# Stacks of the first head chunk built on TensorE by table products, and the group maximum split in two on GpSimd, in an eight-core two-layer cross-attention kernel

## The chip, the cores and the metric

One Trainium2 chip, all eight of its cores. Each core works on one of eight batch elements and never talks to the others. The metric is the device time of one launch in microseconds (us), that of the slowest core. TensorE is written PE, VectorE DVE, ScalarE ACT, GpSimd POOL, and SP is the engine that only issues transfers (DMA).

## The reference

Two cross-attention layers in sequence over the same context, 16 heads of 16 channels, for each batch element 512 query rows and 1024 context rows of 256 channels:

```
# layer 0: x (512 x 256), ctx (1024 x 256)
Q, K, V = x @ Wq.T + bq, ctx @ Wk.T + bk, ctx @ Wv.T + bv      # then 16 heads of 16
a  = softmax(Q K^T / 4) @ V                                    # each head
y  = layernorm(a @ Wo.T + bo + x) * gamma + beta
# layer 1: weights rounded to -1, 0, 1 times a scale (the mean of |W|)
xn = layernorm(y) * gamma1 + beta1
q, k, v = xn @ tern(Wq).T + bq1, ctx @ tern(Wk).T + bk1, ctx @ tern(Wv).T + bv1
out = y + softmax(q k^T / 4) @ v @ tern(Wo).T + bo1
```

All inputs and outputs are f32. The text below says layer one for the first layer (l = 0 in the code) and layer two for the second.

## The kernel before

**Units and steps.** A unit is one layer for one half of the queries (256 rows); there are four, two to each layer. A unit has four groups of four heads; G counts the 16 groups. A group has eight steps, one to each block of 128 context rows, so there are 128 steps, s. In step s PE makes the scores of its block (L646, four products into `ps`), ACT takes their exponential (L812, into `probs`), and two steps later PE multiplies it by the values (L668, eight products into `po`).

**Exact products from rounded parts.** PE multiplies in a rounded f32 form, so what must be exact is split into a rounded high part and the rest, the low part. Keys and queries are laid out as stacks: in `k_stack` and `q_stack` every channel has four rows (three products high-high, low-high, high-low, and a fourth row). In the fourth row the keys hold ones, and in some of these rows the queries take the two parts of the negative row maximum, so that the score product subtracts the maximum. Before the change each stack is built by transfers that write every fourth partition: for a projected chunk (128 channels, eight heads) `k_split` and `q_split` hold the two parts, `stack_k` on SP issues three transfers for each group of heads (L434), `stack_q` on POOL three for each chunk (L402).

**Maxima.** For each group 16 max products (L551) put scores into one of the three banks of `ring`, and a reduction on DVE (L868) takes the maximum out of each. When the last tile of a group is reduced, DVE joins the two halves of the keys twice, once exact into `nm` (L852) and once rounded into `nm_parts` (L853), and, one tile later, subtracts one from the other (L856). PE then turns these two parts round (L559, the item `("maxT", G)`), ACT copies them to `nm_t` (L756), and SP places them in the stack (`place_max`, L450). The score product of step 8G waits for it. PE meets `("maxT", G)` at the end of step 8G - 4, behind the first two max products of the group after.

**Order.** Nothing is scheduled at run time: `plan_items` writes out one list of items (`PLAN`), the start (`PLAN[-1]`) and then each step, and every engine walks through it. Tables of steps say where the rest stands: `K1_STEPS` the key projections of layer two (12, 14, 18, 23), whose parts POOL splits (L380, L382) and SP stacks four and five steps after the second of each chunk; `QUANT_STEPS` where POOL rounds the weights (L1019, L1021, L1022, about 4.9 us for each weight, and six operations for the last); `ADD_STEPS` where POOL adds biases. Queues are strictly in order, so whatever stands behind a waiting instruction waits too.

**The start.** Three key and query projections of the first chunk and three of the second (L516), each emptied by ACT (rounded part, L713) and DVE (rest, L938), the transfers of the stacks, four value items `("v", 0, n)`, then 24 max products (`FIRST_TILES`), with the value items, `("maxT", 0)` and `("bo", 0)` (the output bias) among them. The sums of |W| for the weight scale run on ACT (L799) before step 0.

## Time and profile before

| | us |
|---|---|
| median of 3 runs | 297.34 (297.26 to 297.51) |
| the profiled execution, whole | 297.72 |
| its span on the slowest core (core 1; mean granted clock 0.916) | 296.2 |
| spans of the other cores | 290.0 to 295.8 |
| first max product on PE | 28.91 |
| first score product (step 0) | 49.46 |

The span runs from the first to the last instruction of the slowest core; 1.5 us of the execution lie around it. Busy on core 1: PE 83%, DVE 72%, ACT 57%, POOL 24%. The order of the engines by busy time does not say which one sets the end, since the kernel's parts have different limits: one reads the chain of waits for where PE stands still, the timeline around these places for what it waits for, and the windows for the clock that TensorE was granted, where 1.00 stands for 2.4 GHz and 0.50 for 1.2 GHz.

### The profile page before, as it was taken

How to read it: one execution, taken by the hardware profiler on the slowest of the kernel's cores; microseconds unless marked ns; L12 is line 12 of the kernel's file. 1: busy time of each engine (PE TensorE's matmuls, PEld its weight loads, DVE VectorE, ACT ScalarE, POOL GpSimd, SP SyncE). 2: the span in 40 equal slices, each digit the busy share in tenths (PEclk: the TensorE clock that was granted, in tenths of full speed). 3: DMA queues.
4: the chain of work that ended last, by engine and by line, in shares of the span. 5: the costliest groups of instructions: out<-in, count | busy, mean ns of one | idle time of the engine just before them, and what ended most of it. 6: DMA issues, size and time to landing. Idle time of an engine off the chain costs nothing.

```text
span 296.2 us, 6672 instructions; the slowest of 8 cores (290.0 to 296.2 us)
## 1 busy us (share of the span) xinstructions
PE 245.7 (83%) x2026; PEld 129.4 (44%) x2026; DVE 213.9 (72%) x411; ACT 167.5 (57%) x211; POOL 71.8 (24%) x69
## 2 busy tenths in 40 slices
PE   0495979999989858978999898886889898996893
PEld 0385735444544423533574444433433444543341
DVE  4552597688779838897658899887776899788034
ACT  0646101477767636575775676566544676566760
POOL 8157700891505940052020000132320000000000
PEclk9998685599999968997999999999975999999798
DMA  6949950020072630000130000000300000100001
GB/s 112 326 114 253 254 158 1 3 72 20 2 185 50 155 82 19 2 20 1 24 110 1 21 11 11 18 4 4 126 2 12 10 20 1 55 4 18 2 22 35
DMA packets 10641, 17.35 MB, mean 59 GB/s; under 512 B 1568, under 2 KB 7584, under 8 KB 10608
## 3 DMA queue, kind: packets, MB, share of 16 engines
q1 hardware_dynamic: 9200, 13.97, 18.0%
q0 software_dynamic: 864, 2.43, 2.5%
q10 hardware_dynamic: 544, 0.52, 0.8%
q8 instruction: 19, 0.31, 0.4%
q14 instruction: 14, 0.11, 0.1%
HBM read 4.79 MB, written 0.52 MB: 18 GB/s over the span
## 4 chain that ended last, share of the span: by engine, by line
PE 56%; DVE 14%; issue 13%; DMA 7%; ACT 5%; SPq 2%; POOL 1%; DVEq 1%; ACTq 0%; POOLq 0%
PE po L668 16%; PE ps L646 13%; PE ring L551 13%; DVE negmax L868 8%; PE ps L516 4%; PE ring L524 3%; DMA probs<-ctxT 3%; PE ring L533 3%; DMA q_stack<-q_split 2%; PE ring L559 2%; SPq L434 2%; ACT probs L812 1%; DMA q_stack<-nm_t 1%; DVE nm_parts L856 1%; ACT full L723 1%
## 5 line engine op out<-in xcount | busy, mean ns | idle before, releaser
L868 DVE TENSOR_REDUCE negmax<-ring 128x1 f32<-128x512 f32 x256 | 163.1, 683 | 44.4 <-PE ring L551 42.7
L812 ACT ACTIVATE probs<-ps 128x1024 f32<-128x1024 f32 x128 | 129.8, 1024 | 56.3 <-PE ps L646 54.9
L551 PE MATMUL ring<-k_stack,q_stack 64*128 64x512 f32 x256 | 77.4, 462 | 11.4 <-DVE negmax L868 6.5
L646 PE MATMUL ps<-q_stack,k_stack 64*128 64x256 f32 x512 | 68.9, 347 | 3.0 <-DMA q_stack<-nm_t 3.0
L646 PEld LDWEIGHTS ps<-q_stack,k_stack 64*128 64x128 f32 x512 | 42.0, 199 | 53.2 <-issue 52.6
L668 PE MATMUL po<-probs,vx 128*32 128x256 f32 x768 | 63.7, 404 | 0.7 <-ACT o_raw L779 0.2
L551 PEld LDWEIGHTS ring<-k_stack,q_stack 64*128 64x128 f32 x256 | 39.4, 206 | 24.7 <-issue 24.0
L668 PEld LDWEIGHTS po<-probs,vx 128*32 128x32 f32 x768 | 15.6, 110 | 25.8 <-issue 25.7
L908 DVE RECIPROCAL dens<-dens 128x64 f32<-128x64 f32 (+1 forms) x32 | 16.1, 528 | 11.0 <-DMA dens<-o_raw 11.0
L668 PE MATMUL po<-probs,k_split 128*32 128x256 f32 x256 | 22.9, 435 | 0.9 <-ACT o_raw L779 0.8
L1062 POOL TENSOR_TENSOR rstd<-var,mhalf 128x2 f32<-128x2 f32 x4 | 2.9, 714 | 68.4 <-DVE var L838 68.4
L756 ACT CAST nm_t<-ring 8x256 fp32r<-8x256 f32 x16 | 5.8, 360 | 23.6 <-PE ring L559 23.6
L516 PE MATMUL ps<-ctx_hl,w_hl 128*128 128x512 f32 x24 | 8.3, 514 | 11.8 <-ACT ctx_hl L784 11.8
L559 PE MATMUL ring<-cols,nm_parts 128*8 128x128 f32 x32 | 6.3, 278 | 13.5 <-DVE nm_parts L856 13.5
L516 PEld LDWEIGHTS ps<-ctx_hl,w_hl 128*128 128x128 f32 x24 | 6.1, 257 | 13.2 <-issue 11.7
L533 PE MATMUL ring<-wo,attn 128*128 128x256 f32 x32 | 8.9, 401 | 1.9 <-DVE attn L930 1.8
L559 PEld LDWEIGHTS ring<-cols,nm_parts 128*8 128x8 f32 x32 | 1.9, 83 | 19.8 <-issue 19.7
L402 POOL DMA_DIRECT2D q_stack<-q_split x9 | 5.1, 571 | 19.8 <-DVE q_split L380 16.9
L723 ACT ACTIVATE full<-ring,cols,gam 128x512 f32<-128x512 f32 (+1 forms) x8 | 5.2, 669 | 8.0 <-PE ring L524 8.0
L668 PEld LDWEIGHTS po<-probs,k_split 128*32 128x32 f32 x256 | 5.4, 113 | 8.4 <-issue 7.1
L779 ACT COPY o_raw<-po 128x256 f32<-128x256 f32 x16 | 5.9, 371 | 4.2 <-PE po L668 4.2
L516 PEld LDWEIGHTS ps<-w_hl,ctx_hl 128*128 128x128 f32 x48 | 7.5, 234 | 1.4 <-issue 1.3
(103 smaller groups left out, 183.1 us busy)
## 6 DMA issues: line engine op xcount, KB each, us to landing
k_stack<-k_split SPq DMA_DIRECT2D x18, 256.0 KB, 4.6
k_stack<-k_split_next SPq DMA_DIRECT2D x6, 256.0 KB, 5.8
probs<-ctxT SPq DMA_DIRECT2D x2, 512.0 KB, 8.8
dens<-o_raw SPq DMA_DIRECT2D x15, 64.0 KB, 1.9
attn<-o_raw SPq DMA_DIRECT2D x15, 64.0 KB, 2.0
q_stack<-q_split POOLq DMA_DIRECT2D x3, 256.0 KB, 5.8
q_stack<-q_split_next POOLq DMA_DIRECT2D x3, 256.0 KB, 6.9
q_stack<-q_split SPq DMA_DIRECT2D x6, 128.0 KB, 2.5
```

The costliest lines, as they stand in the source:

```text
L434: sp.dma_start(k_stack[l][t:P:TERMS, 2 * g:2 * g + 2, :].bitcast(F32), buf[rows, part, :].bitcast(F32)).then_inc(k_stacked[l, g], 16)
L516: mm = nc.tensor.matmul(dst, a, b, start=(n + c == 0), stop=(n + c == len(pairs) + NC - 2))
L524: mm = nc.tensor.matmul(dst, a, b, start=(c + part == 0), stop=(c + part == NC))
L533: return nc.tensor.matmul(dst[:, 0:D], attn[:, c, P * qb:P * qb + P], wo[:, u // 2, c, :], start=(c == 0), stop=(c == NC - 1))
L551: mm = nc.tensor.matmul(dst, q_stack[lane, 2 * g + j, at:at + P], k_stack[l][lane, 2 * g + j, BANK * kh:BANK * kh + BANK], start=True, sto ...
L559: mm = nc.tensor.transpose(dst[0:2 * GH, P * qb:P * qb + P], nm_parts[:, G % 2, qb].rearrange("p k h -> p (k h)").bitcast(F32), eye)
L646: mm = nc.tensor.matmul(ps[:, s % 2, i, HQ * j:HQ * j + HQ], k_stack[l][lane, 2 * g + j, P * kb:P * kb + P], q_stack[lane, 2 * g + j, HQ * ...
L668: mm = nc.tensor.matmul(po[HROWS * h:HROWS * h + VCOLS, :], v[:, h, :], probs[:, s % PROBS, HQ * h:HQ * h + HQ], start=(kb == 0), stop=(kb ...
L723: op = nc.scalar.activation(full_of(item)[:, cs], src[:, cs], ACT.Identity, bias=bias_qk[:, l, m, c:c + 1], scale=gam[:, m:m + 1])
L812: nc.scalar.activation(probs[:, s % PROBS, :], ps[:, s % 2].rearrange("p i n -> p (i n)"), ACT.Exp, scale=SCALE).then_inc(probs_ready, 1)
L868: nc.vector.tensor_reduce(negmax[:, G % 2, kh, col:col + 1], src, AX.X, ALU.max, negate=True).then_inc(vector_emptied, 1)
L908: nc.vector.reciprocal(d, d).then_inc(dens_inverted, 1)
```

## The change

**First chunk.** The stacks of chunk 0 of layer one (groups 0 and 1 of units 0 and 1) are no longer written by transfers. The parts of the projection lie in `k_split_next` and `q_split` with one row for each channel of the chunk, and PE multiplies them by a table of zeros and ones that sends each row to its places in the stack: items `("sk", pair, kh)` and `("sq", pair)`, two products each (high, low), twelve items in all. ACT copies each result into the stack; for the keys its bias adds the ones. POOL writes the tables at the start out of the unit matrix in `cols`.

**Second chunk.** Its keys and queries are now emptied by ACT whole, into `full`, and split on POOL (`split_full`), where DVE did the low part before. Keys still go through `stack_k` (six transfers), queries through `stack_q` on POOL (three).

**Order of the start.** Two items of chunk 0 and the first stacks come first; the projections of chunk 1, the other stack items and the value items stand among the 24 max products. `("v", 0, 3)` is now in step 0, `("bo", 0)` in step 18, the sums of |W| on ACT in steps 2 to 5, `("gam",)` in step 5. `K1_STEPS` are 10, 11, 17 and 18, `QUANT_STEPS` 5, 13, 21 and 29, `ADD_STEPS` 27, 29, 88 and 91.

**Maximum.** DVE joins the halves once (into `nm`), behind the first tile of the next group, and POOL makes the two parts: a copy that rounds and a subtraction (`split_max`), in POOL's queue at the beginning of step 8G - 4.

**Inputs.** x, the context and the weights are packed on the host so that each partition reads one run of 2 or 4 KB; the second half of the context is issued by ACT, behind the weights. ACT does one exponential of a single column at its start (`warm`).

```diff
@@ plan
-K1_STEPS = (12, 14, 18, 23)
+ABS_STEPS = (2, 3, 4, 5)
+GAM_STEP = 5
+K1_STEPS = (10, 11, 17, 18)
-QUANT_STEPS = (1, 3, 5, 24)
-BO1_STEP = 84
-ADD_STEPS = (17, 20, 88, 91)
+QUANT_STEPS = (5, 13, 21, 29)
+BO_STEPS = (18, 84)
+RES_STEP = 18
+ADD_STEPS = (27, 29, 88, 91)
@@ PE
+                elif kind in ("sk", "sq"):
+                    pair, of = item[1], ("k", 0, 0, item[2]) if kind == "sk" else ("q0", 0)
+                    for part, ready in ((0, part_high), (1, part_low)):
+                        pe.wait_ge(ready, PART_NUMBER[of] + 1)
+                        pe.wait_ge(spread_set, 5)
+                        table = spread[kind, part][:, P * pair:P * pair + P]
+                        mm = nc.tensor.matmul(dst, table, part_src(of)[part], start=(part == 0), stop=(part == 1))
@@ ACT
+            act.wait_ge(ones_set, 1)
+            nc.scalar.activation(warm[:], ones[:, 0:1], ACT.Exp)
...
+                elif kind == "sk":
+                    _, pair, kh = item
+                    nc.scalar.activation(k_stack[0][:, pair, BANK * kh:BANK * kh + BANK], src, ACT.Identity,
+                                         bias=one_in_max_rows).then_inc(scalar_emptied, 1)
+                elif kind == "sq":
+                    nc.scalar.copy(q_stack[:, item[1], :], src).then_inc(scalar_emptied, 1)
@@ DVE
-                    nc.vector.tensor_tensor(whole, first, second, ALU.min).then_inc(max_joined, 1)
-                    nc.vector.tensor_tensor(high, by_block(first), by_block(second), ALU.min).then_inc(max_joined, 1)
-                else:
-                    dve.wait_ge(max_joined, 2 * G + 2)
-                    nc.vector.tensor_tensor(low, by_block(whole), high.bitcast(F32), ALU.subtract
-                                            ).then_inc(max_split, 1)
+                nc.vector.tensor_tensor(nm[:, G % 2, :], first, second, ALU.min).then_inc(max_joined, 1)
@@ POOL
+            def split_max(G):
...
+                pool.wait_ge(max_joined, G + 1)
+                if G >= 2:
+                    wait_emptied(pool, ("maxT", G - 2))
+                nc.gpsimd.tensor_copy(high, whole).then_inc(max_high, 1)
+                pool.wait_ge(max_high, G + 1)
+                nc.gpsimd.tensor_tensor(low, whole, high.bitcast(F32), ALU.subtract).then_inc(max_split, 1)
...
+            for item in PLAN[-1]:
+                if item in FULL_NUMBER:
+                    split_full(pool, nc.gpsimd, item)
+            stack_q(pool, 0, 1)
+            split_max(0)
```

**What stands where, PE at the start.** Before the change, from the first projection to the first max products; L516 are projections, L551 max products:

```order
L516 MATMUL ps<-ctx_hl,w_hl 128x512 x12
L516 MATMUL ps<-x_hl,w_hl 128x512 x6
L516 MATMUL ps<-ctx_hl,w_hl 128x512 x12
L516 MATMUL ps<-x_hl,w_hl 128x512 x6
L516 MATMUL ps<-w_hl,ctx_hl 128x256 x24
L551 MATMUL ring<-k_stack,q_stack 128x512 x3
L516 MATMUL ps<-w_hl,ctx_hl 128x256 x12
```

After it, the same place; L536 are projections, L608 table products (their tables lie in `k_stack`), L576 max products:

```order
L536 MATMUL ps<-ctx_hl,w_hl 128x512 x6
L536 MATMUL ps<-x_hl,w_hl 128x512 x6
L536 MATMUL ps<-ctx_hl,w_hl 128x512 x6
L608 MATMUL ps<-q_split,k_stack 128x512 x2
L608 MATMUL ps<-k_split_next,k_stack 128x512 x4
L576 MATMUL ring<-k_stack,q_stack 128x512 x2
L536 MATMUL ps<-ctx_hl,w_hl 128x512 x6
L576 MATMUL ring<-k_stack,q_stack 128x512 x2
```

The first max product stood behind 60 projection products and the stack transfers; now it stands behind 18 projection products and six table products.

**POOL before `("maxT", 0)` and `("maxT", 1)`.** After the change, POOL's queue from the first split of chunk 1 on; L405 and L407 are the two halves of `split_full`, L427 the transfers of `stack_q`, L1057 and L1059 those of `split_max`:

```order
L405 CAST k_split<-full 128x512
L407 TENSOR_TENSOR k_split<-full,k_split 128x512
L405 CAST q_split_next<-full 128x512
L407 TENSOR_TENSOR q_split_next<-full,q_split_next 128x512
L427 DMA q_stack<-q_split_next 32x4x512 x3
L1057 CAST nm_parts<-nm 128x2x4
L1059 TENSOR_TENSOR nm_parts<-nm,nm_parts 128x2x4
L1144 MEMSET k_stack 128x8192
```

The first split of a maximum has moved from DVE to a place in POOL's queue behind the last query split and its three transfers.

**POOL before `("maxT", 2)`.** Before the change, POOL's queue around the first two key splits of layer two (L380, L382) had no part of a maximum in it:

```order
L1022 TENSOR_TENSOR w_hl<-late 128x512
L380 CAST k_split<-full 128x512
L382 TENSOR_TENSOR k_split<-full,k_split 128x512
L380 CAST k_split<-full 128x512
L382 TENSOR_TENSOR k_split<-full,k_split 128x512
```

After it:

```order
L1073 TENSOR_TENSOR w_hl<-late 128x512
L405 CAST k_split_next<-full 128x512
L407 TENSOR_TENSOR k_split_next<-full,k_split_next 128x512
L405 CAST k_split_next<-full 128x512
L407 TENSOR_TENSOR k_split_next<-full,k_split_next 128x512
L1057 CAST nm_parts<-nm 128x2x4
L1059 TENSOR_TENSOR nm_parts<-nm,nm_parts 128x2x4
```

The two parts of group 2's maximum now come out of POOL behind both key splits, whose projections PE makes in steps 10 and 11; PE takes them up at the end of step 12.

## Rows read from the trace of the kernel before

**Rows 1.** Timeline of the start: start, length in us, engine, line, operation, count.

```profile
9.28 1.28 ACT L784 ACT_TABLE_LOAD   x1 [9.28 <-DMA probs<-ctxT]
10.57 1.04 ACT L784 CAST ctx_hl<-probs 128x1024 fp32r<-128x1024 f32 x1
...
11.76 5.46 PE L516 MATMUL ps<-ctx_hl,w_hl 128*128 128x512 f32 x12 [11.76 <-ACT ctx_hl L784]
...
18.11 0.75 DVE L938 SCALAR_TENSOR_TENSOR k_split<-ps,cols,k_split 128x512 fp32r<-128x512 f32 x1 [1.22 <-ACT k_split L713]
...
18.71 2.88 PE L516 MATMUL ps<-ctx_hl,w_hl 128*128 128x512 f32 x12
...
20.28 1.79 POOL L402 DMA_DIRECT2D q_stack<-q_split  x3 [2.92 <-ACT q_split L713]
...
24.44 0.63 ACT L799 ACTIVATE full<-res 128x512 f32<-128x512 f32 x1
...
24.98 0.19 ACT L799 ACTIVATION_READ_ACCUMULATOR full<-res 128x1 f32 x1
...
28.91 1.19 PE L551 MATMUL ring<-k_stack,q_stack 64*128 64x512 f32 x3 [3.09 <-DMA q_stack<-q_split]
...
49.46 0.81 PE L646 MATMUL ps<-q_stack,k_stack 64*128 64x256 f32 x4
```

**Rows 2.** Windows of the start: stretch, its us, PE busy, granted clock, DMA share, GB/s.

```profile
34.00:35.00 1.00, 1.00 (x6) 0.62 0.90 188
...
58.00:59.00 1.00, 1.00 (x14) 0.68 0.00 0
```

**Rows 3.** Timeline of PE in steps 6 and 7: their score products.

```profile
61.38 0.50 PE L646 MATMUL ps<-q_stack,k_stack 64*128 64x256 f32 x4
...
62.61 0.50 PE L646 MATMUL ps<-q_stack,k_stack 64*128 64x256 f32 x4
```

**Rows 4.** Timeline of POOL: a key split, one of weight rounding, a small operation.

```profile
73.06 0.61 POOL L380 CAST k_split<-full 128x512 fp32r<-128x512 f32 x1 [6.04 <-ACT full L723]
73.82 1.29 POOL L382 TENSOR_TENSOR k_split<-full,k_split 128x512 fp32r<-128x512 f32 x1
...
96.84 1.57 POOL L1019 TENSOR_SCALAR late<-wo,thr 128x512 f32<-128x512 f32 x1
...
128.55 0.20 POOL L1065 TENSOR_TENSOR shift<-mv,rstd 128x2 f32<-128x2 f32 x1
```

**Rows 5.** Timeline of one maximum (group 8) from join to PE.

```profile
167.15 0.17 DVE L852 TENSOR_TENSOR nm<-negmax 128x8 f32<-128x8 f32 x1 [0.24 <-DVE negmax L868]
...
167.36 0.69 DVE L868 TENSOR_REDUCE negmax<-ring 128x1 f32<-128x512 f32 x1
167.97 0.16 DVE L856 TENSOR_TENSOR nm_parts<-nm,nm_parts 128x8 fp32r<-128x8 f32 x1
...
168.27 0.38 PE L559 MATMUL ring<-cols,nm_parts 128*8 128x128 f32 x2 [0.77 <-DVE nm_parts L856]
```

**Rows 6.** The page's groups: PE's turn of the maxima, all 16 groups.

```profile
L559 PE MATMUL ring<-cols,nm_parts 128*8 128x128 f32 x32 | 6.3, 278 | 13.5 <-DVE nm_parts L856 13.5
```

**Rows 7.** Timeline of PE and SP around step 32, and later turns.

```profile
97.91 5.91 SPq L434 DMA_DIRECT2D k_stack<-k_split  x6
...
100.23 0.38 PE L559 MATMUL ring<-cols,nm_parts 128*8 128x128 f32 x2 [0.77 <-DVE nm_parts L856]
...
107.47 0.80 PE L646 MATMUL ps<-q_stack,k_stack 64*128 64x256 f32 x4 [2.98 <-DMA q_stack<-nm_t]
...
117.12 0.38 PE L559 MATMUL ring<-cols,nm_parts 128*8 128x128 f32 x2 [0.77 <-DVE nm_parts L856]
...
133.36 0.38 PE L559 MATMUL ring<-cols,nm_parts 128*8 128x128 f32 x2 [1.38 <-DVE nm_parts L856]
...
180.11 0.38 PE L559 MATMUL ring<-cols,nm_parts 128*8 128x128 f32 x2 [0.78 <-DVE nm_parts L856]
```

**Rows 8.** Window of 2 us behind the turn at 133.36; columns as above.

```profile
134.00:136.00 2.00, 2.00 (x16) 0.50 0.01 4
```

More of the change, by code:

```diff
@@ L136, in plan_items @@
         side[V1_STEPS[n]].append(("v", 1, n))
-    side[BO1_STEP].append(("bo", 1))
+    for l in range(NL):
+        side[BO_STEPS[l]].append(("bo", l))
     for u in range(UNITS - 1):
@@ L212, in build_program @@
         zeros = sb("zeros", [P, HQ])
+        warm = sb("warm", [P, 1])
         k_split_next = sb("k_split_next", [P, 2, SK], F32R)
@@ L324, in build_program @@
         PART_NUMBER = {item: n for n, item in enumerate(PARTS)}
-        FULLS = [item for item in PARTS if item[0] == "q1" or item[1] == 1 and item[0] == "k"]
+        FULLS = [item for item in PARTS
+                 if item[0] == "q1" or item == ("q0", 1) or item[0] == "k" and item[1:3] != (0, 0)]
         FULL_NUMBER = {item: n for n, item in enumerate(FULLS)}
@@ L373, in split_full @@
             eng.wait_ge(part_full, FULL_NUMBER[item] + 1)
-            if item[0] == "k":
-                wait_k_stacked(eng, item[2], 0)
-            else:
-                for c in range(NC if item[1] == 1 else 1):
-                    wait_q_stacked(eng, item[1], c)
+            if item[0] == "k" and item[1] == 1:
+                if item[2] == 0:
+                    wait_emptied(eng, ("sk", GH - 1, KH - 1))
+                else:
+                    wait_k_stacked(eng, 0, 1)
+            elif item == ("q1", 0):
+                wait_emptied(eng, ("sq", GH - 1))
+            elif item == ("q1", 1):
+                for c in range(NC):
+                    wait_q_stacked(eng, 1, c)
             ops.tensor_copy(hi, full_of(item)).then_inc(part_high, 1)
@@ L542, in fill @@
                     c = g // 2
-                    if item == max_tiles(G)[0]:
+                    if (l, c) == (0, 0):
+                        if half == 0 and (qb, i) == (0, 0):
+                            if kh == 0:
+                                wait_emptied(pe, ("sq", 2 * g + j))
+                            wait_emptied(pe, ("sk", 2 * g + j, kh))
+                    elif item == max_tiles(G)[0]:
                         pe.wait_ge(k_stacked[l, g], len(K_PART) * 16)
@@ L804, in _ @@
                     empty(item)
-                if item == ("q0", 1):
-                    for n, m in enumerate((K, V, Q, O)):
-                        sum_abs(n, m)
             for s in range(STEPS):
@@ L865, in empty @@
                     if item == max_tiles(G)[0] and G >= 2:
[L867 removed]
+                        dve.wait_ge(max_joined, G - 1)
                     nc.vector.tensor_reduce(negmax[:, G % 2, kh, col:col + 1], src, AX.X, ALU.max,
                                             negate=True).then_inc(vector_emptied, 1)
[L872 to L878 removed]
+                    if item == max_tiles(G)[0] and G > 0 and not joined_at_once(G - 1):
+                        join_max(G - 1)
+                    if item == max_tiles(G)[-1] and joined_at_once(G):
+                        join_max(G)
                 elif kind == "gam":
@@ L974, in _ @@
                                     ).then_inc(wq_low, 1)
-            low_ctx(1)
             dve.wait_ge(x_high, 1)
             nc.vector.tensor_tensor(x_hl[:, 1], raw_x, x_hl[:, 0].bitcast(F32), ALU.subtract).then_inc(x_low, 1)
+            low_ctx(1)
             for item in PLAN[-1]:
-                if item in PART_NUMBER:
+                if item in PART_NUMBER and item not in FULL_NUMBER:
                     low_part(item)
@@ L1083, in _ @@
             for s in range(STEPS + 1):
+                for item in PLAN[s]:
+                    if item[0] == "maxT":
+                        split_max(item[1])
                 if s in QUANT_STEPS[:3]:
```

162 lines of the change are left out of this document (89 added, 73 removed).

## The prediction

> **What bounds the kernel now.** I read the chain of waits first, then the timeline at each place where PE stands still, and last the windows for the clock. The slowest core's mean clock of 0.916 says that stretches at half clock are part of the time. Three places matter. First the start: nothing but projections and transfers until the first max product at 28.9, which waited 3.09 for a stack transfer, and the first score product only at 49.46 [rows 1]. Second the turn of each maximum: PE stood still before it in most groups, 13.5 us in sum [rows 6], since PE has run ahead and the two parts come from DVE behind a tile [rows 5]. Third step 32: SP placed the maximum behind six stack transfers (5.91 of issue), so PE waited 2.98 and then went on at half clock: its four score products took 0.80 there and 0.50 in step 6 [rows 3, 7]. Between these places a warm step takes about 1.3 (1.23 between two score products in rows 3), DVE needs two tiles of 0.69 at most [rows 5] for each, and the two run in step; a wait of either is then time lost.
>
> The clock: before 28.9 PE had been idle for 3.09 [rows 1], and its work behind that ran at half clock (three max products in 1.19); the clock came back in the window at 34 to 35 [rows 2], 5.7 us after work began again. It fell again in the thin work of the first tiles and came back at 58 to 59. It also fell in the 2.98 pause before step 32 and after one of 1.38 at 133.4 [rows 7, 8], not after those of 0.77.
>
> **Part 1, up to the first score product.** `warm` takes the table load of 1.28 from behind the landing of the context [rows 1]: the first cast starts at 9.3 and PE at about 10.5 instead of 11.76. In rows 1 the cast begins where the load ends, so I take 1.28, hidden under the transfer. (The Trainium skill, ScalarE: Activation LUTs, What ACT_TABLE_LOAD costs, adds about 1.38 us of drain to a load of 1.28 us; no gap of that size follows the load in rows 1, so the trace does not agree. By that page 2.7 us would leave this place.) The packed inputs shorten transfers that end near 9 anyway; I give them nothing, and 0.5 as the upper bound.
>
> Before the first max product stand 18 projection products. At the start twelve took 5.46 (0.455 each), after 18.7 twelve took 2.88 (0.24) [rows 1]. With the same 7 us of slow start, 15 at 0.455 and 3 at 0.24 end at 18.0. ACT and DVE empty the last one after the other (0.75 each with hand-overs, 1.7 [rows 1]), two table products follow: first max product at 20.2, 8.7 earlier than before. From there PE has, up to `("maxT", 0)`, 18 max products (half of the cold 0.40 of rows 1, 0.21), 18 projection and 16 table products at 0.24, and about 1 us of waits for the first copies: 12.9, so it is there at 33.1. But the maximum now comes from POOL, behind the split of the last queries. Their projection ends 2.0 before that point, at 31.1. Then ACT 0.8 (near the 0.75 of the like form in rows 1), POOL 0.61, 1.29 and gaps of 0.15 [rows 4], the issue of three transfers 1.79 [rows 1], the two small operations 0.8 (part 3): 36.8. PE stands 3.7 us, longer than the pause that cost the clock before. Behind it wait six max products, one stack item and 36 value products (half of 0.24, as they have half the columns): 6.4 warm, 12.3 at half clock. If the clock returns after 5.7 again [rows 2], the rest is done warm in 3.4, and step 0 starts at 46.0 instead of 49.46. Bounds: 43.2 if the clock never falls, 49.1 if it stays low. **-3.4**.
>
> Steps 0 to 5 took 11.9 (49.46 to 61.38) [rows 1, 3], nearly all at half clock. Warm they would take 7.8, but they take on `("v", 0, 3)` (1.5) and on ACT the four sums: 0.82 each [rows 1] beside an exponential of 1.02, where a step has 1.3, so 2.2 in sum, and PE waits for the last of them at `("gam",)`, 0.6. Together 12.1: **+0.2**. ACT's twelve stack copies, 9 us at the 0.75 of the same form in rows 1, lie under PE's 26 us between the first max product and step 0.
>
> **Part 2, the pause at step 32 goes.** The keys of layer two are projected by step 18, their two halves have separate buffers, and SP issues the last six stack transfers right behind step 22, so the placing for step 32 finds the queue empty. From turn to turn these eight steps took 16.89 (100.23 to 117.12) with the pause and the cold stretch, a plain group 11.84 (168.27 to 180.11) [rows 5, 7]: **-5.05**. What is late next there is POOL: it rounds the last weight from step 29 on (three operations of 1.57, three of 1.29 and gaps, 9.1 [rows 4]), adds a bias and sets ones before it may split group 5; about **+0.3**.
>
> **Part 3, the hand-over to POOL.** Before: last tile ends, 0.24 of wait, two joins, a tile of 0.69, the subtraction, PE 0.14 later; 1.36 from the end of the last tile [rows 5]. After: tile at once (0.69), join 0.17, of which half lies under the tile's end, then to POOL 0.15, copy 0.20, gap 0.15, subtraction 0.20, to PE 0.12. That is 1.65: DVE gets its bubble of 0.45 back, but PE comes 0.3 later, and in the loop of rows 5 DVE has only one tile left and then waits for PE. The cost of 0.20 is that of the nearest small operation on POOL [rows 4]; bounds 0 (the wait is made up later) and 0.7 for each group. Eight plain groups at 0.3, two that are joined at once (11 and 15) at 0.35, and groups 6 and 10 at 0.65, where POOL is busy with the normalised rows (the wait of 1.38 in rows 7 had the same neighbour): **+4.4**. Of DVE's saved work nothing comes back, since it lies before a wait of DVE. (A rule that speaks against this change: the Trainium skill, GPSIMD Engine Reference, Elementwise — side-by-side cycle accounting, has about 156 ns of dispatch in each instruction and a ratio of 1.96 to VectorE. As an estimate from that page, twice the 0.16 of rows 5 would be 0.31 for each operation; the sum would be 2.6 us higher.)
>
> **Part 4, group 2.** PE projects the two key halves at the end of steps 10 and 11, 1.14 each (4 products at 0.285). Counted from the start of step 10 they end at 2.45 and 4.9. ACT copies (0.8, the second at 5.0 to 5.85), POOL splits (0.61, 1.29 and gaps: 8.15), then the maximum, 8.8. PE is there at 6.3: it stands 2.5, where before it did not wait at all in this group. **+2.4**. A pause of 2.5 lies between 1.38 and 2.98, both of which brought the clock down [rows 7, 8]; a cold stretch like the one of part 2 (5.05 less the pause of 2.98) costs **+2.0**.
>
> **Part 5, small terms.** `("bo", 0)` moves from the start into step 18: +0.5, between nothing and its 0.5. `place_attn(1)` now stands on SP behind six stack transfers and the load of x, and DVE's reciprocals of step 20 wait for it: +0.4, bounds 0 and 2. **+0.9**.
>
> **Sum.** -3.4 + 0.2 - 5.05 + 0.3 + 4.4 + 2.4 + 2.0 + 0.9 = +1.75 on the profiled execution of 297.72, which is 0.38 above the median: 299.1.
>
> **Rivals.** (a) The clock holds: the pause of 3.7 at the start and that of 2.5 in group 2 do not bring it down, or shorten each other. Then step 0 starts at 43.2 (-2.8) and part 4 loses its 2.0: 294.3. For it: PE's work between the max products is dense now, where before it was thin [rows 2]. Against it: both pauses of about 3 us brought it down [rows 2, 8]. (b) The hand-over is free: part 3 falls to 0 since DVE gets its 0.45 back and steps have slack: 294.7. Against it: after the turn DVE waits for PE in rows 5. (c) Slower by clock: in the eight plain groups PE's wait grows from 0.77 to 1.07. Before, the clock did not fall at 0.77 and did at 1.38. If the point lies at or under 1.1, three such groups cost 2.0 each: 305.1. It decides from 1.1 on. (d) No change: the wait in group 2 comes as worked out but leaves the clock alone; 297.1, and the edit moves time from the start and step 32 into turns of the maxima. The change not doing what it says (the first max product not earlier) would need table products that wait for POOL's tables; POOL is done with them by 11, so I leave that out.
>
> **Chances.** Forecast 0.32, (a) 0.27, (b) 0.14, (c) 0.14, (d) 0.13. About 0.2% is what a measurement of this kernel can tell from no change. So faster 0.41, same 0.13, slower 0.46. The range takes in (a) and (b) and the bounds of part 1 and of group 2, and leaves out (c) and the lowest tail: 292.5 to 303.5. Both signs hold much of the chance; the forecast's own range is 297.5 to 301.5.
>
> **What would show it.** Right: first max product near 20, a PE wait of 3 to 4 for `nm_parts` before the last tiles of the start, step 0 near 46, no wait for `nm_t` before step 32, PE's wait before the turn of group 2 of about 2.5 with half clock behind it, and plain turns with a wait near 1.07 put down to POOL. Wrong: step 0 before 44 or after 48, plain turns that wait 0.8 or less, or over 1.5, or a clock at 1.00 behind group 2's turn.

## The result and the profile after

| | before | after |
|---|---|---|
| median of the runs | 297.30 us (4 runs) | 303.83 us (4 runs, 302.43 to 304.05) |
| ratio, 95% interval | | 1.020 (1.016 to 1.024) |
| profiled execution, its span | 297.72, 296.2 | 303.68, 302.0 |

The changed kernel is slower by 2%. The forecast of 299.1 had the sign and a little over a quarter of the size. 303.83 lies at the upper edge of its range of 303.5: 0.3 above it as it stands, just inside it (303.3) if the ratio is taken of the 297.34 that the forecast started from. Here and below a ratio uses only executions in which neither die was slowed, while the median beside it is over all of them, and a trace of a slowed execution (297.16, the first of the combined kernels) is read for its start and its waits alone. First the page: clock, turns of the maxima, and the same groups as in [rows 6].

```profile
span 302.0 us, 6824 instructions; the slowest of 8 cores (299.6 to 302.0 us)
...
PEclk9999978999799999995999999989998997998798
...
L1057 POOL CAST nm_parts<-nm 128x8 fp32r<-128x8 f32 x16 | 3.1, 192 | 99.3 <-DVE nm L897 99.3
...
L584 PE MATMUL ring<-cols,nm_parts 128*8 128x128 f32 x32 | 6.5, 285 | 23.4 <-POOL nm_parts L1059 23.4
```

PE now waits 23.4 us at its turns, where it waited 13.5, and all of it for POOL's subtraction. That is 9.9 more; the kernel lost 6.5 and had gained 4.7 at step 32 (the table below), so the turns are the first place to look. The timeline of the slowest core's start, in the columns of [rows 1]:

```profile
7.66 1.04 ACT L832 CAST ctx_hl<-probs 128x1024 fp32r<-128x1024 f32 x1 [3.62 <-DMA probs<-ctxT]
...
13.07 1.04 ACT L838 CAST x_hl<-probs 128x1024 fp32r<-128x1024 f32 x1 [3.50 <-DMA probs<-xT]
...
14.26 2.90 PE L536 MATMUL ps<-x_hl,w_hl 128*128 128x512 f32 x6 [2.51 <-ACT x_hl L838]
...
22.01 0.50 PE L576 MATMUL ring<-k_stack,q_stack 64*128 64x512 f32 x2
22.44 1.65 PE L536 MATMUL ps<-ctx_hl,w_hl 128*128 128x512 f32 x6
...
26.53 0.60 PE L576 MATMUL ring<-k_stack,q_stack 64*128 64x512 f32 x2
27.06 0.74 PE L608 MATMUL ps<-k_split_next,k_stack 128*128 128x512 f32 x2
27.72 0.50 PE L576 MATMUL ring<-k_stack,q_stack 64*128 64x512 f32 x1
28.15 1.65 PE L536 MATMUL ps<-ctx_hl,w_hl 128*128 128x512 f32 x6
...
36.83 1.28 POOL L407 TENSOR_TENSOR q_split_next<-full,q_split_next 128x512 fp32r<-128x512 f32 x1
...
37.43 0.70 DVE L897 TENSOR_TENSOR nm<-negmax 128x8 f32<-128x8 f32 x1
38.04 1.78 POOL L427 DMA_DIRECT2D q_stack<-q_split_next  x3
...
39.82 0.20 POOL L1057 CAST nm_parts<-nm 128x8 fp32r<-128x8 f32 x1
40.17 0.20 POOL L1059 TENSOR_TENSOR nm_parts<-nm,nm_parts 128x8 fp32r<-128x8 f32 x1 [0.15 <-POOL nm_parts L1057]
40.52 0.38 PE L584 MATMUL ring<-cols,nm_parts 128*8 128x128 f32 x2 [2.83 <-POOL nm_parts L1059]
...
48.94 0.49 PE L576 MATMUL ring<-k_stack,q_stack 64*128 64x512 f32 x1
...
51.89 0.50 PE L679 MATMUL ps<-q_stack,k_stack 64*128 64x256 f32 x4 [0.42 <-ACT vx L778]
```

The context is cast at 7.66, but x landed only at 13.07. The first max product came 6.9 earlier than in [rows 1] (28.91), and step 0 stood at 51.89, 2.4 later than the 49.46 there. So 9.3 us were lost between these two rows.

The stages of the slowest core, before and after, in us (the 16 turns are PE's transposes of the maxima):

| | before | after | after less before |
|---|---|---|---|
| first max product | 28.91 | 22.01 | -6.9 |
| step 0 | 49.46 | 51.89 | +2.4 |
| step 6 | 61.38 | 63.79 | +2.4 |
| turn of group 2 | 71.71 | 77.90 | +6.2 |
| turn of group 3 | 86.32 | 94.27 | +7.9 |
| turn of group 4 | 100.23 | 107.74 | +7.5 |
| turn of group 5 (behind step 32) | 117.12 | 119.93 | +2.8 |
| turn of group 9 | 180.11 | 184.06 | +3.9 |
| end of the span | 296.2 | 302.0 | +5.8 |

These are the slowest cores. In the mean of the eight cores the first max product came 7.4 earlier, step 0 came 1.9 later, and the end 7.0 later.

Of the 9.9 us that PE waits more at its turns, 6.0 lie in the first three (groups 0 to 2) and 4.0 in the thirteen others.

The timeline from step 5 to the turn of group 2, and a plain one (group 8) to set beside [rows 5]:

```profile
63.50 0.35 PE L634 MATMUL ring<-absum,ones 128*128 128x4 f32 x2 [1.13 <-ACT full L849]
63.79 0.50 PE L679 MATMUL ps<-q_stack,k_stack 64*128 64x256 f32 x4
...
76.01 1.26 POOL L407 TENSOR_TENSOR k_split_next<-full,k_split_next 128x512 fp32r<-128x512 f32 x1
77.22 0.19 POOL L1057 CAST nm_parts<-nm 128x8 fp32r<-128x8 f32 x1
...
77.90 0.38 PE L584 MATMUL ring<-cols,nm_parts 128*8 128x128 f32 x2 [2.58 <-POOL nm_parts L1059]
...
170.90 0.16 DVE L897 TENSOR_TENSOR nm<-negmax 128x8 f32<-128x8 f32 x1
...
171.26 0.19 POOL L1057 CAST nm_parts<-nm 128x8 fp32r<-128x8 f32 x1 [16.52 <-DVE nm L897]
171.59 0.20 POOL L1059 TENSOR_TENSOR nm_parts<-nm,nm_parts 128x8 fp32r<-128x8 f32 x1
...
171.94 0.38 PE L584 MATMUL ring<-cols,nm_parts 128*8 128x128 f32 x2 [1.07 <-POOL nm_parts L1059]
```

And the clock in windows behind four turns (columns: stretch, its us, busy time and instructions of each engine, granted clock, DMA share, GB/s):

```profile
80.00:84.00 4.00, 4.00 (x38) 2.07 (x34) 2.95 (x6) 2.05 (x2) 2.13 (x2) 0.77 0.82 169
...
137.00:143.00 6.00, 6.00 (x40) 2.69 (x42) 3.59 (x9) 2.45 (x4) 1.14 (x3) 0.50 0.00 1
172.00:178.00 6.00, 6.00 (x64) 3.12 (x63) 4.81 (x8) 4.46 (x5) 0.00 (x0) 1.00 0.00 1
...
249.00:255.00 6.00, 5.90 (x49) 2.72 (x48) 4.46 (x9) 3.67 (x5) 0.00 (x0) 0.72 0.01 4
```

Behind the waits of 2.58 (group 2), 2.09 (group 6) and 1.36 (group 13) the clock of this core stood at its lower level for part or all of the window; behind the plain 1.07 it did not fall.

### The profile page after: what moved, and what is told of

Read it like the earlier page. It is cut to its first block, busy times and chain, and to the rows that moved or that the text cites. A ratio compares the mean times of both kernels' runs of the same rounds, so it can differ in the third digit from the quotient of the medians.

```text
span 302.0 us, 6824 instructions; the slowest of 8 cores (299.6 to 302.0 us)
## 1 busy us (share of the span) xinstructions
PE 250.5 (83%) x2050; PEld 130.2 (43%) x2050; DVE 208.4 (69%) x376; ACT 175.3 (58%) x224; POOL 83.2 (28%) x110
## 4 chain that ended last, share of the span: by engine, by line
PE 57%; issue 13%; DVE 10%; POOL 8%; ACT 5%; DMA 4%; DVEq 1%; POOLq 0%; SPq 0%; ACTq 0%
PE po L701 16%; PE ps L679 13%; PE ring L576 12%; PE ps L536 6%; DVE negmax L908 5%; DMA probs<-xT 4%; PE ring L544 3%; PE ring L553 3%; PE ring L584 2%; PE ps L608 2%; ACT full L764 1%; POOL nm_parts L1057 1%; POOL nm_parts L1059 1%; DVE nm L897 1%; DVE stats L883 1%
## 5 line engine op out<-in xcount | busy, mean ns | idle before, releaser
L576 PE MATMUL ring<-k_stack,q_stack 64*128 64x512 f32 x256 | 72.8, 444 | 4.7 <-DVE negmax L908 4.1
L679 PE MATMUL ps<-q_stack,k_stack 64*128 64x256 f32 x512 | 68.0, 344 | 0.4 <-ACT vx L778 0.4
L679 PEld LDWEIGHTS ps<-q_stack,k_stack 64*128 64x128 f32 x512 | 41.0, 196 | 50.7 <-issue 50.0
L576 PEld LDWEIGHTS ring<-k_stack,q_stack 64*128 64x128 f32 x256 | 36.7, 197 | 17.4 <-issue 16.6
L1057 POOL CAST nm_parts<-nm 128x8 fp32r<-128x8 f32 x16 | 3.1, 192 | 99.3 <-DVE nm L897 99.3
L701 PEld LDWEIGHTS po<-probs,vx 128*32 128x32 f32 x768 | 15.7, 110 | 26.2 <-issue 26.0
L584 PE MATMUL ring<-cols,nm_parts 128*8 128x128 f32 x32 | 6.5, 285 | 23.4 <-POOL nm_parts L1059 23.4
L536 PE MATMUL ps<-ctx_hl,w_hl 128*128 128x512 f32 x24 | 9.0, 526 | 8.8 <-ACT ctx_hl L832 8.8
L536 PEld LDWEIGHTS ps<-ctx_hl,w_hl 128*128 128x128 f32 x24 | 5.9, 257 | 10.7 <-issue 9.6
L796 ACT ACTIVATE k_stack<-ps,cols 128x512 fp32r<-128x512 f32 x8 | 5.5, 688 | 4.6 <-PE ps L608 4.6
L427 POOL DMA_DIRECT2D q_stack<-q_split x6 | 3.3, 555 | 16.9 <-DVE q_split L405 16.9
```

The source lines that it names most:

```text
L536: mm = nc.tensor.matmul(dst, a, b, start=(n + c == 0), stop=(n + c == len(pairs) + NC - 2))
L576: mm = nc.tensor.matmul(dst, q_stack[lane, 2 * g + j, at:at + P], k_stack[l][lane, 2 * g + j, BANK * kh:BANK * kh + BANK], start=True, sto ...
L584: mm = nc.tensor.transpose(dst[0:2 * GH, P * qb:P * qb + P], nm_parts[:, G % 2, qb].rearrange("p k h -> p (k h)").bitcast(F32), eye)
L679: mm = nc.tensor.matmul(ps[:, s % 2, i, HQ * j:HQ * j + HQ], k_stack[l][lane, 2 * g + j, P * kb:P * kb + P], q_stack[lane, 2 * g + j, HQ * ...
L701: mm = nc.tensor.matmul(po[HROWS * h:HROWS * h + VCOLS, :], v[:, h, :], probs[:, s % PROBS, HQ * h:HQ * h + HQ], start=(kb == 0), stop=(kb ...
L1057: nc.gpsimd.tensor_copy(high, whole).then_inc(max_high, 1)
```

## The experiments

The theory behind them: the time went into the hand-over to POOL and into what POOL has queued ahead of it. The rival: the start itself, whose table products keep PE busy where transfers did it before.

**VectorE splits again** (changed kernel, POOL's part undone).

```diff
-                nc.vector.tensor_tensor(nm[:, G % 2, :], first, second, ALU.min).then_inc(max_joined, 1)
...
+                    nc.vector.tensor_tensor(whole, first, second, ALU.min).then_inc(max_joined, 1)
+                    nc.vector.tensor_tensor(high, by_block(first), by_block(second), ALU.min).then_inc(max_joined, 1)
+                else:
...
+                    nc.vector.tensor_tensor(low, by_block(whole), high.bitcast(F32), ALU.subtract
...
-            split_max(0)
```

> The changed kernel with one part undone: VectorE again joins the maxima with a tile between, and makes both parts itself. Everything else of the change stays. My theory (the hand-over to GpSimd, and what is queued ahead of it there, is where the time went): the wait of 2.8 us before the last tiles of the start, that of 2.6 in group 2 and about 0.3 in each of ten turns go, and with them the clock dips behind the first two; 304 falls by about 9, to 293 to 297, and plain turns wait 0.77 again. Rival (the longer start is the cause: 22.0 for the first max product and a prologue bound by TensorE): the turns hide in slack, and only 1 to 3 us come back, 301 to 303.

Ratio to the kernel before 0.994 (0.989 to 0.999), against 1.020: 2.6%, 7.7 us, go with this one part. The three waits did what was expected:

```profile
38.42 0.38 PE L587 MATMUL ring<-cols,nm_parts 128*8 128x128 f32 x2 [0.93 <-DVE nm_parts L909]
...
71.42 1.29 POOL L410 TENSOR_TENSOR k_split_next<-full,k_split_next 128x512 fp32r<-128x512 f32 x1
71.78 0.96 DVE L905 TENSOR_TENSOR nm<-negmax 128x8 f32<-128x8 f32 x1 [0.24 <-DVE negmax L921]
...
73.84 0.38 PE L587 MATMUL ring<-cols,nm_parts 128*8 128x128 f32 x2 [0.71 <-DVE nm_parts L909]
...
165.07 0.38 PE L587 MATMUL ring<-cols,nm_parts 128*8 128x128 f32 x2 [0.77 <-DVE nm_parts L909]
```

2.83 became 0.93, 2.58 became 0.71, and 1.07 became 0.77. Behind group 2 the clock stayed at 1.00. What is left of the change is worth only 0.6%, though the pause before step 32 (4.7) is gone in it. In the mean of the cores its first max product comes 7.5 earlier than before the change and its step 0 no earlier (48.4 against 48.2), so the rebuilt start gains nothing; the turn of group 2 then comes 2.1 later (72.4 against 70.3). Of the 1.9 by which the changed kernel's step 0 is late, 1.6 goes with POOL's split (50.0 against 48.4).

**GpSimd splits, in the kernel before.**

```diff
-                    nc.vector.tensor_tensor(low, by_block(whole), high.bitcast(F32), ALU.subtract
...
+            split_max(0)
             for s in range(STEPS + 1):
+                for item in PLAN[s]:
+                    if item[0] == "maxT":
+                        split_max(item[1])
```

> The kernel before with one part of the change alone: GpSimd splits each negative maximum, VectorE joins at once. My theory: PE's wait in a plain turn grows from 0.77 to about 1.07, groups 6 and 10 to about 2.1; 4 to 6 us slower, 301 to 303.5. Rival (the hand-over costs nothing since VectorE gets its bubble back): within 1 us of 297.3.

319.43, ratio 1.070 (1.067 to 1.074): 21 us slower, four times what the theory expected. Plain turns wait 1.07, groups 6 and 10 2.12 and 2.07, as worked out. Most of the rest are three turns: 3.87 in group 1, 8.74 in group 3, 6.50 in group 4. There POOL rounded weights or split keys. That led to the next run.

**The same with POOL's other work moved away.**

```diff
-QUANT_STEPS = (1, 3, 5, 24)
+QUANT_STEPS = (5, 13, 21, 29)
```

> The kernel before with the hand-over to GpSimd as in the experiment on GpSimd's split alone (319.4), but with GpSimd's other work moved out of the way: the rounding of the weights of layer two at steps 5, 13, 21, 29 as in the changed kernel, and the first split ahead of the setting of ones. My theory: the 22 us of that experiment were its queue (waits of 3.87, 8.74 and 6.50 in groups 1, 3 and 4), and the hand-over by itself costs 0.3 in a plain group and 0.65 to 0.75 in groups 6 and 10; this kernel then takes 301 to 304. Rival (the hand-over is costly wherever it stands, by its clock dips): 308 or more.

321.84, ratio 1.081 (1.075 to 1.088). The expectation missed: groups 1 and 4 fell to 1.16 and 1.08, but group 3 waits as before, and a new wait of 7.34 stands before step 16. The timeline says why:

```profile
81.04 1.26 POOL L1026 TENSOR_TENSOR w_hl<-late 128x512 fp32r<-128x512 f32 x1
82.38 0.38 SPq L480 DMA_DIRECT2D res<-x  x1
...
84.11 0.59 SPq L455 DMA_DIRECT2D q_stack<-nm_t  x1
...
87.65 0.80 PE L651 MATMUL ps<-q_stack,k_stack 64*128 64x256 f32 x4 [7.34 <-DMA q_stack<-nm_t]
...
103.08 0.61 POOL L385 CAST k_split<-full 128x512 fp32r<-128x512 f32 x1 [14.85 <-DMA k_stack<-k_split]
103.83 1.26 POOL L387 TENSOR_TENSOR k_split<-full,k_split 128x512 fp32r<-128x512 f32 x1
105.03 0.19 POOL L1010 CAST nm_parts<-nm 128x8 fp32r<-128x8 f32 x1
...
105.72 0.59 PE L564 MATMUL ring<-cols,nm_parts 128*8 128x128 f32 x2 [8.77 <-POOL nm_parts L1012]
```

POOL's third key split waits for the transfers out of the one key buffer, and the maximum of group 3 is queued behind that waiting instruction. So a hand-over of 0.4 us of work can be late by 8.8. In the changed kernel the second key buffer takes this wait away. The wait before step 16 is made by the edit itself: SP loads x into `res` (L480) in step 10, and first waits until POOL has rounded the second weight, which was in step 3 and is now in step 13; the maximum of group 2 is placed behind that load. (The changed kernel loads x in step 18.) All eight cores wait 7.0 to 7.5 there. So this run does not show the hand-over in the clear, and its time says nothing of what that costs; the combined kernel with POOL's split, below, does. How the rest of its loss parts into waits and clock (mean 0.877 on its slowest core, 0.916 before) I did not separate.

**The second key split behind the maximum of group 2.**

```diff
-K1_STEPS = (10, 11, 17, 18)
+K1_STEPS = (10, 13, 17, 18)
```

> The changed kernel with one size changed: the second key half of layer two is projected at step 13 and not at step 11, so that GpSimd splits it behind the maximum of group 2 and not ahead of it. My theory: the wait of 2.6 us in group 2 falls to about 1.1 to 1.4 and the half clock behind it goes as well; 3 to 4.5 us faster, 299.5 to 301. Rival (the clock falls there for another reason, or the time is lost in group 3 instead): 302 to 304.

303.17, ratio 1.018 (1.013 to 1.023): no difference from the 1.020 of the changed kernel that this can tell. The wait fell only to 1.83, and the clock fell behind it as before. The split of the first half is still in the way, in another manner:

```profile
74.09 1.27 POOL L407 TENSOR_TENSOR k_split_next<-full,k_split_next 128x512 fp32r<-128x512 f32 x1
74.47 0.91 DVE L897 TENSOR_TENSOR nm<-negmax 128x8 f32<-128x8 f32 x1
75.58 0.19 POOL L1057 CAST nm_parts<-nm 128x8 fp32r<-128x8 f32 x1 [0.22 <-DVE nm L897]
...
76.26 0.49 PE L584 MATMUL ring<-cols,nm_parts 128*8 128x128 f32 x2 [1.83 <-POOL nm_parts L1059]
```

DVE's join of 8 columns takes 0.91 and not 0.16, and ends when POOL's subtraction ends. The projection moved to step 13 then lies between the turns of groups 2 and 3 (17.66 from one to the other, against 16.37). The theory's size was wrong here; the rival on group 3 held.

**The kernel before with a second key buffer and earlier keys.**

```diff
-K1_STEPS = (12, 14, 18, 23)
+K1_STEPS = (12, 14, 17, 18)
...
-                buf = k_split_next if item[1:3] == (0, 1) else k_split[:].bitcast(F32R)
+                buf = k_split_next if item[1:3] in ((0, 1), (1, 0)) else k_split[:].bitcast(F32R)
...
+            nc.scalar.activation(warm[:], ones[:, 0:1], ACT.Exp)
```

> The kernel before with only two parts of the change: the first half of the keys of layer two is split into the second buffer and the last two key products come at steps 17 and 18, and the table of the exponential is loaded before the context lands. My theory: the pause of 2.98 us before step 32 and the half clock behind it go (5.05 by my sum), and 1.3 at the start: 291 to 292.5. Rival (the time is lost again in later turns, or the clock dips elsewhere): 295 to 297.

296.84, ratio 0.995 (0.991 to 0.999): the total is the rival's. From the turn of group 4 to that of group 5 it took 11.82 where the kernel before took 16.89, so the 5 us are there, and step 0 comes 1.4 earlier in the mean of the cores (the table load). But group 3 now waits 2.01, at half clock behind it:

```profile
85.22 1.27 POOL L383 TENSOR_TENSOR k_split<-full,k_split 128x512 fp32r<-128x512 f32 x1
...
85.53 0.98 DVE L855 TENSOR_TENSOR nm<-negmax 128x8 f32<-128x8 f32 x1 [0.24 <-DVE negmax L871]
...
87.88 0.38 PE L560 MATMUL ring<-cols,nm_parts 128*8 128x128 f32 x2 [2.01 <-DVE nm_parts L859]
```

**The same with the last key product at step 20**, `K1_STEPS = (12, 14, 18, 20)`.

> The kernel before with the second buffer for the first keys of layer two and the earlier table load, and with key products at steps 12, 14, 18 and 20 in place of 17 and 18. In the run with 17 and 18, VectorE's join of group 3 took 0.98 and not 0.16 while GpSimd subtracted the low part of the keys, and TensorE waited 2.01. Theory: with 20, that wait falls back to 0.8 and nothing dips: 2 us better than 17 and 18, 292.5 to 294.5. Rival: the wait moves on to the placing for step 32, and it stays at 296 or above.

296.35, ratio 0.995 (0.992 to 0.998). The wait of group 3 fell to 0.91 and the clock held behind it, but the time did not follow. The slowest core lost it in two other places: from turn 4 to turn 5 it took 13.16, and from turn 7 to turn 8 19.17, where 11.82 and 16.09 stand in the run with 17 and 18. A row of PE ahead of turn 4, and the windows around it with the clock:

```profile
97.64 0.47 PE L552 MATMUL ring<-k_stack,q_stack 64*128 64x512 f32 x1 [0.67 <-DVE negmax L871]
...
96.00:100.00 4.00, 2.56 (x28) 1.12 (x21) 3.66 (x8) 1.74 (x3) 1.78 (x2) 1.00 0.15 42
100.00:104.00 4.00, 4.00 (x32) 1.59 (x32) 2.31 (x4) 2.38 (x3) 0.00 (x0) 0.57 0.01 2
```

The wait at the turn was the plain 0.77, but PE had also waited 0.67 for a bank shortly before: it was busy 2.56 of the 4 us from 96 to 100. With 17 and 18 the 0.77 stood alone there and the clock held. A miss; whether the two waits together brought the clock down, or what else did, I leave open.

**More table products** (each first one three times).

```diff
                         table = spread[kind, part][:, P * pair:P * pair + P]
+                        if part == 0:
+                            nc.tensor.matmul(dst, table, part_src(of)[part], start=True, stop=True)
+                            nc.tensor.matmul(dst, table, part_src(of)[part], start=True, stop=True)
```

> The changed kernel, where each of the twelve stack items issues its first table product three times and not once: 24 more table products, all before step 0, with the output unchanged. My theory: the start is bound by TensorE's products, and one of them costs 0.365 and not the 0.24 that I had taken; step 0 comes 24 x 0.365 = 8.8 later, at about 60. Rival (the products fill waits of TensorE for the copies and for the ring): under 3 us later.

310.06, 6.2 more than the changed kernel (two runs). On the same core, from the first max product to PE's last work before the turn it took 18.97 and not 15.68, 3.3 more with 16 extra products. Two pairs of max tiles, which took 0.75 and 0.53 in the changed kernel (25.12 and 26.53), take 0.43 here and give back 0.4, so an extra product costs 0.23, the 0.24 that I had taken and not 0.365. The 0.365 is half of 0.73, which holds a change of kind. Step 0 came only 2.6 later in the mean of the cores, the size that the rival gave, since POOL's wait at the turn took part of it up (1.91, not 2.83). The rest of the 6.2 is not in the start: the last turn waits 4.38 and not 2.45, for a reason that I leave open. In the rows of the start a pair of table products takes 0.66 to the next item (27.06 to 27.72), and two at 0.235 would be 0.47. Also a max tile alone takes 0.43 (27.72 to 28.15), as long as a pair of tiles (22.01 to 22.44), whose products run side by side on the two halves of the rows. I had priced each tile at half of a pair.

**Tiles in pairs** (on the best kernel below; items of the start stand at even places only).

```diff
-               9: [("k", 0, 1, 1)], 11: [("sq", 2)], 12: [("sk", 2, 0)], 13: [("sk", 2, 1)], 14: [("q0", 1)],
-               16: [("sq", 3)], 17: [("sk", 3, 0)], TILES + RING - 1: [("maxT", 0)], 20: [("sk", 3, 1)],
+               10: [("k", 0, 1, 1)], 12: [("sq", 2), ("sk", 2, 0)], 14: [("sk", 2, 1), ("q0", 1)],
+               16: [("sq", 3)], 18: [("sk", 3, 0)], 20: [("maxT", 0), ("sk", 3, 1)],
```

> The best kernel so far (290.7), where the items of the start are put between pairs of max tiles and no longer between the two tiles of a pair. Theory: TensorE's two products of a pair overlap (a pair and a single tile both take 0.43 to the next item), so I under-priced the start by taking 0.21 for each tile; from tile 8 to tile 20 nine groups of tiles become seven, and step 0 stands 0.9 us earlier behind the first max product: 289 to 290.2. Rival (VectorE, that reads each tile in 0.69, or ScalarE's copies set the pace there): nothing moves, 290.3 to 291.5.

291.05, ratio 0.9745 (0.972 to 0.977), the same as without it (0.9765). From the first max product to the last projection, the same work in two orders, it took 10.50 in the mean of the cores and not 11.42, and no core is more than 0.03 off: the price of a lone tile is confirmed. But PE on the slowest core then waits 1.24 and 0.34 for DVE's reductions ahead of the turn, which the rival had named, and the end does not move. (Step 0 stands 27.1 behind the first max product, against 28.5 without it; that is no clean comparison, since the first combined kernel, with the same start as the latter, has 27.5.)

**The context behind x.**

```diff
             sp.dma_start(raw_x, x_cols).then_inc(x_t_in, 16)
+            sp.dma_start(raw_ctx[:, 1], ctx_cols[1]).then_inc(ctx_in[1], 16)
...
-            act.dma_start(raw_ctx[:, 1], ctx_cols[1]).then_inc(ctx_in[1], 16)
```

> The changed kernel with one edit: the second half of the context is loaded on the queue of SP behind x, and not by ScalarE beside it. My theory: x landed at 13.07 because it shared the engines of the DMA with that half; now it lands about 2 us earlier, the first max product comes at 18 to 20 and all later times move with it: 301 to 302.5. Rival (the maximum of group 0 waits for GpSimd anyway, which ends when it did): 303 to 304.

302.20, ratio 1.015 (1.010 to 1.021), 1.6 better than the changed kernel, though the intervals overlap. In the mean of the eight cores the first max product moved from 20.7 to 19.0, the turn of group 0 from 39.2 to 37.5, step 0 from 50.0 to 48.3 and the turn of group 2 from 77.4 to 75.6: a landing about 1.7 earlier goes through all of the start and beyond it.

**All that helped, together**: VectorE's split, the context behind x, and the keys at 12, 14, 18 and 20.

```diff
-K1_STEPS = (10, 11, 17, 18)
+K1_STEPS = (12, 14, 18, 20)
```

> The changed kernel with three edits: VectorE joins and splits the maxima as before; the second half of the context is loaded behind x and not beside it; the keys of layer two are projected at steps 12, 14, 18 and 20. Theory: x lands 2 us or more earlier, so the first max product moves from 22.0 to about 19.8 and step 0 to 47.5; no key projection stands ahead of the maxima of groups 2 and 3; 290 to 293 us in all. Rival (TensorE's amount of work sets the start, and a landing moves nothing): step 0 at 49 and 294 to 296.

291.78, ratio 0.979 (0.974 to 0.983). It beats both kernels. The first max product stands at 18.6 and step 0 at 46.1 in the mean of the cores, the turns of groups 2 and 3 wait for nothing that counts (0.17 at most).

**The same with POOL's split.**

```diff
+            split_max(0)
...
+                    if item[0] == "maxT":
+                        split_max(item[1])
```

> The best kernel so far (291.8) with the split of the maxima back on GpSimd; no key product and no key split stands ahead of the maxima of groups 2 and 3 there, so this is the hand-over by itself. My theory: plain turns wait 1.07 and not 0.77, groups 6 and 10 2.1 and not 1.35, and the start 2.8 and not 0.93, so about 8 x 0.3 + 2 x 0.75 + 1.9 + 1 for smaller ones = 6.8, with the dip behind the start another 1: 298 to 300. Rival (VectorE's saved work and slack take part of it back): 293 to 295.

297.86, ratio 1.0005 (0.997 to 1.004). By the ratios that is 2.2%, 6.6 us, more than without it, and about 1.7 either way by the two intervals. This is the hand-over by itself, with nothing queued in its way in groups 2 and 3:

```profile
37.08 0.58 PE L585 MATMUL ring<-cols,nm_parts 128*8 128x128 f32 x2 [2.82 <-POOL nm_parts L1059]
...
164.56 0.38 PE L585 MATMUL ring<-cols,nm_parts 128*8 128x128 f32 x2 [1.06 <-POOL nm_parts L1059]
```

The turn of group 0 came 1.9 later in the mean of the cores (37.1 against 35.2). That leaves 4.7 for the fifteen others.

This kernel differs from the one with the context behind x in `K1_STEPS` alone, 12, 14, 18 and 20 for 10, 11, 17 and 18: 1.0005 against 1.015, 4.3 us. In the mean of the cores it takes 27.2 from step 6 to the turn of group 3 and the other 31.8. The intervals leave about 1.9 either way. So the place of the key products, the two ahead of group 2's maximum above all, cost the changed kernel about 4 us.

**The sums of absolute values spread out.**

```diff
-ABS_STEPS = (2, 3, 4, 5)
-GAM_STEP = 5
+ABS_STEPS = (1, 3, 5, 7)
+GAM_STEP = 8
-QUANT_STEPS = (5, 13, 21, 29)
+QUANT_STEPS = (8, 13, 21, 29)
```

> The best kernel so far (291.8) with the four sums of absolute values at steps 1, 3, 5, 7 and not at 2, 3, 4, 5, and the sum over partitions at step 8 and not 5. Theory: in steps 2 to 5 ScalarE has 1.02 + 0.83 of work for a step of 1.3, so TensorE waits 0.5 to 1.1 for the last sum; spread out, that wait goes and with it the half clock behind it on some cores: 289.5 to 291. Rival (the wait is slack): 291 to 292.5.

290.74, ratio 0.9765 (0.972 to 0.981). PE no longer waits for the last sum (0.49 on the slowest core of the kernel without it), and from step 0 to step 6 it takes 10.3 and not 11.1 in the mean of the cores. Against 0.9785 for the kernel without it the gain is 0.2%, and the intervals overlap; it is the lowest median of the study, and I don't claim the difference. The combination as such is 2.3% faster than the kernel before.

## Why the prediction was right or wrong

**Part 1, the start (-3.4 forecast, +2.4 measured): wrong, and more than the error of the whole.** Step 0 was 5.9 later than forecast (51.89 against 46.0), beyond the 48 that the prediction named as a sign of being wrong. The span grew by 5.8 where 1.75 was forecast, an error of 4.1; that it is no larger is luck, as the later parts took 1.8 of the start's error back. The four steps of the sum:

- The first max product at 20.2: it came at 22.01, +1.8. Two terms were mis-sized. The first cast began 2.9 earlier (7.66 against 10.57), where 1.3 was forecast for the table load and nothing for the packed inputs. Against that stands x's landing, which had no term: PE waited 2.51 for its cast, since the second half of the context now shares the DMA with it. The run with the context behind x got 1.7 back.
- 12.9 from there to the turn: it took 15.7 (22.01 to 37.69, where PE's wait of 2.83 begins), +2.8. The terms that were mis-sized are the max tiles and the table products. Three projections at 1.6 are 4.8, eight pairs of table products at 0.66 are 5.3, and twelve places with one tile or two at 0.43 are 5.2, in sum 15.3; the last 0.4 is in the two pairs of tiles that took 0.75 and 0.53. I had 0.21 for a tile (3.8 in all) and 0.48 for a pair of table products (3.8), which left out what PE pays when it goes from 128 rows to 64 and back. The runs with more table products and with tiles in pairs show each price. (The Trainium skill, TensorEngine Tiling (Array Packing), Key Properties, says that going from one tiling mode to another drains the engine; the 0.66 for a pair against 0.47 for two of one kind agrees.)
- POOL's wait of 3.7: it was 2.83. The mechanism was right to the row, last queries, three transfers, then the two small operations. -0.9.
- 9.2 from the turn to step 0: 11.4, +2.2. The clock fell, as forecast (0.61 in the window of 40 to 44), but came back later than the 5.7 us taken: it was 0.53 from 44 to 48 and 1.00 only from 48 on, more than 7 us behind the turn. Also each value item went with a lone tile, 2.04 for the two when warm (48.94 to 50.98), where I had 1.65, and PE waited 0.42 for ACT before step 0.

**Steps 0 to 5** (+0.2): right in sum, 11.9 (51.89 to 63.79) against the 12.1 forecast, but with other terms. PE waited 1.13 for the last sum, not 0.6, and 1.01 at the turn of group 1, which I had not counted; so the work between was quicker than I had it.

**Part 2, the pause at step 32** (-5.05 + 0.3): right. From turn 4 to turn 5 it took 12.19 and not 16.89, a gain of 4.7, and POOL was in time for group 5, with nothing to spare: PE waited 1.10 there, as in a plain turn.

**Part 3, the hand-over** (+4.4): right. Plain turns wait 1.07 (forecast 1.07), groups 6 and 10 2.09 and 2.11 (1.38 and 0.65 more would be 2.03), the waits of groups 3 to 15 grow by 4.0 in sum, and the best kernel with and without the hand-over differs by 4.7 outside the start. The prediction's terms for one turn add up to 1.60 and not to the 1.65 it gives; the trace has 0.20 from the join to POOL and 0.15 from POOL to PE where 0.15 and 0.12 stand, so the 0.3 holds. POOL's two operations took 0.19 and 0.20, not the 0.31 of the prediction's estimate from the Trainium skill (GPSIMD Engine Reference, Elementwise — side-by-side cycle accounting; its 156 ns of dispatch stand there for VectorE). That DVE's saved work brings nothing back was right in the main (in group 4 of the combined kernels PE waits 1.08 with the hand-over and 1.51 without), and rival (b) falls.

**Part 4, group 2** (+2.4 and +2.0): right. The wait was 2.58, the half clock stood behind it; from step 6 to the turn of group 3 the kernel lost 5.5, where 4.4, 0.5 for `("bo", 0)` and 0.3 for the turn of group 3 were forecast, and moving the key products brought 4.3 back. What I had not seen is that POOL also slows DVE's join there, so that moving one key half away brings little.

**Rivals.** (a), the clock holds: no, it fell at both places. (c), the clock falls at 1.07: no, it stood at 1.00 behind plain turns of the slowest core (172 to 178). (d), no dip behind group 2: no, there was one. **Part 5** can't be read off by itself. Its `("bo", 0)` lies in the stretch of part 4; between the turns of groups 3 and 4, where its other term of 0.4 would lie, the kernel was 0.4 faster than before, so nothing of that term shows.

## What to carry to other kernels

Price an item by what it costs from its start to the start of the next in the order in which it will stand; the mean from a stretch of one kind (0.24, 0.21) is too low when kinds alternate. An operation of 0.2 us that is moved to another engine's in-order queue costs what stands ahead of it there, waiting instructions included: 0.3 in a plain turn, 2.6 behind two key splits, 8.8 where it stood behind one that waits for a transfer. Moving work out of its way can put a new wait elsewhere, as the load of x showed. Where one part of a change pays for another, try them apart: here the same edits less one gave 0.6%, and 2.3% with three placements changed as well.

## What the runs showed of the hardware that I had not expected

- **A DVE subtraction or minimum of 8 columns took as much as 0.70 to 1.27 and not 0.16** when POOL was in a longer operation with two inputs. In the changed kernel the join of group 6 took 1.18 in this way (wait 2.09). It ended when POOL did: POOL 36.83 + 1.28 = 38.11 and DVE 37.43 + 0.70 = 38.13 in the changed kernel; 72.71 and 72.74 in the first experiment. (The Trainium skill, SBUF — State Buffer, Who interferes with whom, has the rule: a VectorE instruction with two inputs in SBUF contends with a GpSimd one that reads SBUF, the shared ports are locked by one of them, and the order of issue decides which one blocks. The traces agree.) DVE's reductions, which read PSUM, kept their 0.68 beside the same work.
- **Two max products of different row halves take the time of one** when they start together, 0.43 for either. A tile that is moved away from its partner is not cheaper, and its place is not free.
- **The clock is not a function of the wait alone.** Behind waits of 1.33 to 1.37 it was 0.72 in one group and 1.00 in another of the same trace, behind 2.44 in the last group of one kernel 1.00 and behind 2.45 in another 0.50. Behind waits of 1.07 it did not fall on the slowest core of the changed kernel, and behind one of 0.77, with one of 0.67 just before, it did (0.57, the kernel with keys at 20). The price of a wait can only be given with both ends.
